# Score matmuls of the last stage over 32 rows in place of 128

**Trace summary.** One profiled execution on the slowest core, in us unless ns is written; L12 is line 12 of the kernel. 1 busy time (PEld: TensorE's weight loads), 2 busy tenths in 40 slices (PEclk: granted clock), 3 DMA queues, 4 the chain that ended last, 5 costly groups with the idle time before them and its releaser, 6 DMA issues.

```text
span 1874.0 us, 26477 instructions; the slowest of 8 cores (1859.7 to 1874.0 us)
## 1 busy us (share of the span) xinstructions
PE 1751.8 (93%) x9514; PEld 903.4 (48%) x9514; DVE 1804.8 (96%) x1911; ACT 1732.7 (92%) x2403; POOL 394.1 (21%) x569
## 2 busy tenths in 40 slices
PE   9999999999999999999999988888888888888889
PEld 6677666664444444444444445433333333333334
DVE  6889999998999999999999989999999999999998
ACT  7888888888999999999999969999999999999998
POOL 3373221002222122222222221101011010101111
PEclk8888999999999999999999999999999999999999
DMA  5000000002444344442443440000000000000000
GB/s 112 1 1 1 1 1 2 1 1 52 75 70 68 55 67 68 72 71 51 71 68 64 68 94 1 1 1 1 0 1 1 1 1 1 1 1 1 1 1 13
DMA packets 45307, 54.19 MB, mean 29 GB/s; under 512 B 4168, under 2 KB 43352, under 8 KB 45176
## 3 DMA queue, kind: packets, MB, share of 16 engines
q0 software_dynamic: 29328, 40.71, 13.3%
q1 hardware_dynamic: 15848, 11.79, 3.0%
HBM read 2.87 MB, written 0.59 MB: 2 GB/s over the span
## 4 chain that ended last, share of the span: by engine, by line
PE 45%; ACT 29%; DVE 13%; issue 12%; POOL 0%; DVEq 0%; ACTq 0%
ACT ps L880 19%; PE ps L474 18%; PE ps L546 11%; PE ps L555 10%; DVE psum_p L965 7%; ACT p_third L880 4%; DVE negm L978 4%; ACT p_late L880 3%; PE ps L519 2%; ACT p_early L880 2%; PE ps L661 1%; PE ps L719 1%; DVE absd L927 1%; ACT p L817 1%; PE ps L694 1%
## 5 line engine op out<-in xcount | busy, mean ns | idle before, releaser
L978 DVE TENSOR_REDUCE negm<-ps 128x1 f32<-128x1024 f32 x648 | 740.8, 1216 | 10.6 <-PE ps L661 9.9
L661 PE MATMUL ps<-qs,th 128*128 128x512 f32 x1296 | 473.9, 447 | 102.3 <-ACT ps L880 63.4
L880 ACT ACTIVATE ps<-ps,negm 128x1024 f32<-128x1024 f32 x432 | 470.2, 1089 | 0.5
L817 ACT ACTIVATE p<-ps 128x1024 f32<-128x1024 f32 x432 | 411.3, 1027 | 26.4 <-PE ps L546 23.9
L965 DVE TENSOR_TENSOR psum_p<-p,psum_p 128x1536 f32<-128x1536 f32 (+1 forms) x286 | 429.9, 1557 | 5.1 <-ACT p L817 5.1
L927 DVE CUSTOM_DVE_ANT_1 absd<-ps,absd 128x920 f32<-128x920 f32 (+1 forms) x360 | 380.3, 1114 | 27.8 <-PE ps L474 25.6
L474 PE MATMUL ps<-psd,th 128*128 128x460 f32 (+3 forms) x1440 | 387.3, 414 | 2.7 <-DVE part L927 1.7
L546 PE MATMUL ps<-th,ph 98*128 98x512 f32 x1296 | 362.4, 414 | 2.0 <-DVE part L927 1.4
L661 PEld LDWEIGHTS ps<-qs,th 128*128 128x128 f32 x1296 | 192.9, 188 | 354.5 <-ACT ps L880 222.5
L765 ACT ACTIVATE absd<-ps 128x920 f32<-128x920 f32 (+1 forms) x360 | 328.4, 940 | 29.1 <-PE ps L474 14.8
L474 PEld LDWEIGHTS ps<-psd,th 128*128 128x128 f32 (+1 forms) x1440 | 258.8, 199 | 125.8 <-DVE part L927 61.0
(11 more groups left out here) (109 smaller groups left out, 955.5 us busy)
## 6 DMA issues: line engine op xcount, KB each, us to landing
q<-p POOLq DMA_DIRECT2D x138, 192.0 KB, 3.0
q<-p_more POOLq DMA_DIRECT2D x69, 192.0 KB, 3.0
x_sb<-x SPq DMA_DIRECT2D x9, 256.0 KB, 7.1
qs<-warm SPq DMA_DIRECT2D x12, 144.0 KB, 2.5
th<-warm SPq DMA_DIRECT2D x1, 1152.0 KB, 14.6
psd<-warm SPq DMA_DIRECT2D x1, 1152.0 KB, 19.9
qs<-warm SPq DMA_DIRECT2D x1, 1152.0 KB, 8.4
qs<-qk SPq DMA_DIRECT2D x12, 96.0 KB, 2.2
```

What stands on the lines that cost most here:

```text
L661: mm = nc.tensor.matmul(buffer(r)[:, c, :], th[:, t * 128:(t + 1) * 128], qs[:, at:at + BANK], start=True, stop=True)
L817: nc.scalar.activation(p_pair(pair)[:, j * 2 * BANK:(j + 1) * 2 * BANK], ps[:, bank:bank + 2, :].rearrange("p a n -> p (a n)"), ACT.Exp).t ...
L880: nc.scalar.activation(to, scores, ACT.Exp, bias=negm[:, s, n, j:j + 1], accum_out=ssum[:, s, n, j:j + 1]).then_inc(t_exp, 1)
L978: nc.vector.tensor_reduce(negm[:, s, n, j:j + 1], buffer(r).rearrange("p a n -> p (a n)"), AX.X, ALU.max, negate=True).then_inc(t_max, 1)
```

**Timings so far.**

| What | before |
|---|---|
| Time, median of 3 | 1875.75 us (1875.31 to 1876.68) |
| Profiled execution: its own time | 1876.12 us |
| Its span on the slowest core (core 2) | 1874.0 us |
| Spans of the eight cores | 1859.7 to 1874.0 us |
| TensorE (PE) busy | 1751.8 us (93%) |
| VectorE (DVE) busy | 1804.8 us (96%) |
| ScalarE (ACT) busy | 1732.7 us (92%) |
| 1300 to 1400 us: PE, DVE, ACT busy | 84.81, 98.96, 98.19 us |
| 1300 to 1400 us: granted TensorE clock | 1.00 |

**Task.**

```python
def _L0_conv_ref(x, ...):                          # N = 9216, 32 inner channels
    g, theta, phi = proj(Wg, bg), proj(Wt, bt), proj(Wp, bp)
    att = softmax(einsum('bcn,bcm->bnm', theta, phi), axis=-1)
    y = einsum('bnm,bcm->bcn', att, g)
    return einsum('bcn,oc->bon', y, Wo) + bo + x

def _L1_conv_ref(x, ...):                          # C = 64, q and k have 8 channels
    q = einsum('dc,bcn->bnd', Wq, xf) + bq
    k = einsum('dc,bcn->bdn', Wk, xf) + bk
    v = einsum('dc,bcn->bdn', Wv, xf) + bv
    attn = softmax(einsum('bnd,bdm->bnm', q, k), axis=-2)   # over n
    return einsum('bcm,bnm->bcn', v, attn) + x
```

**Modification.** The matmuls of `scores1` read rows 0 to 31 (D = 32) of both operands. The DMAs that zeroed rows 32 to 127 of `qs` are gone, and so are the semaphore `q_zero` and TensorE's wait for it.

```diff
@@ sync engine
-            def zero_rows(at, end):
-                return sp.dma_start(qs[D:K, at:end].bitcast(F32).rearrange("p (a n) -> p a n", n=128),
-                                    warm[0:K - D, :].unsqueeze(1).broadcast_to((K - D, (end - at) // 128, 128)))
-
-            for k, at in enumerate(range(FREED, N, QW)):
-                sp.wait_ge(p_summed, ZERO_EACH * (k + 1))
-                zero_rows(at, at + QW).then_inc(q_zero, 16)
             g = 2 * (B_UNITS // 2 - P_PAIRS) + 1
             sp.wait_ge(p_used, g + 1)
             sp.wait_ge(p_summed, g + 1)
             for u in range(2):
                 sp.wait_ge(q3_added[u], 16 * dma_sums(g - 1 + u))
-            zero_rows(4 * QW, FREED).then_inc(q_zero, 16)
-            zero_rows((THIRDS % 2) * 2 * QW, (THIRDS % 2 + 1) * 2 * QW).then_inc(q_zero, 16)
             sp.wait_ge(z_mm, THIRDS)
-            zero_rows((THIRDS - 1) % 2 * 2 * QW, ((THIRDS - 1) % 2 + 1) * 2 * QW).then_inc(q_zero, 16)
@@ tensor engine, scores1
-                if t == 0 and j == 0:
-                    pe.wait_ge(q_zero, 16 * ZEROS)
                 for c in range(2):
                     at = CHUNKS[j][c] * BANK
-                    mm = nc.tensor.matmul(buffer(r)[:, c, :], th[:, t * 128:(t + 1) * 128], qs[:, at:at + BANK],
+                    mm = nc.tensor.matmul(buffer(r)[:, c, :], th[0:D, t * 128:(t + 1) * 128], qs[0:D, at:at + BANK],
                                           start=True, stop=True)
```

More of the change, by code:

```diff
@@ L67, in attention_kernel @@
     P_SLOTS, P_PAIRS = 6, 3
-    FREED = 4 * QW + 2 * UW
     Z_PAIR = 2
     NORMALISE = (8, 14)
-    assert (N - FREED) % QW == 0
     TT = T // THIRDS
@@ L74, in attention_kernel @@
     assert THIRDS * 2 * UW == N
-    ZERO_EACH = 28
-    ZEROS = (N - FREED) // QW + 3
     X1 = H // (2 * QW)
@@ L238, in attention_kernel @@
         wo_mm, x1_done = sem("wo_mm"), sem("x1_done")
-        q_zero, qk_mm, qk_hi_done, qk_done, k_in = (sem(n) for n in ("q_zero", "qk_mm", "qk_hi_done", "qk_done", "k_in"))
+        qk_mm, qk_hi_done, qk_done, k_in = (sem(n) for n in ("qk_mm", "qk_hi_done", "qk_done", "k_in"))
         q_in = [sem(f"q_in{k}") for k in range(X_SETS)]
```

**After the run.** Slower: a run takes 14.9% more time than it did.

The changed kernel took 2155.35 us (median of 9 runs) against 1875.99 us for the kernel before (10 runs). The ratio is 1.1485, with a 95% interval of 1.1466 to 1.1503: slower by about 279 us. The ratio leaves out runs in which cores of one die took some per cent longer at a lower clock than the others, such as one of 2216.14 us of the changed kernel.

What follows compares the result with a forecast made beforehand. The prediction had TensorE at a lowered clock replace VectorE as the last stage's bound: 160 us, with the clock low for two thirds of it, on top of an unchanged 1874 us, likeliest 2035 us, range 1872 to 2120.

Steps and rivals of the forecast that it cites:

- VectorE paced the last stage before: Last stage: VectorE sets the pace, its 648 chunk maxima idle for only 10.6 us in all.
- fewer rows shorten no matmul: Last-stage score matmuls: taking rows away saves no time; 512 columns took 414 ns over 98 rows, 447 over 128.
- the dropped zeroing and wait are worth about 1 us at most: Before the first scores: zeroing ran beside other work and q's moves end later, so dropping it gains about 1 us at most.
- the clock falls: Last stage: three quarters of the rows without data count as less activity, so TensorE's clock drops for much of it.
- the term for how long the clock stays low: Last stage: clock low for two thirds of the time, costing 160 us.
- the prediction's other term: Last stage, 324 pairs of chunks: some 240 us if the clock stays low throughout.
- the stated range: Whole kernel's time: 1872 to 2120 us, likeliest 2035, wide because the two cases lie apart.
- The 3.0 us that the prediction gave for two chunks: Last stage's steady state at the low clock: two chunks go from 2.26 to about 3.0 us, TensorE setting the pace.
- The prediction's strongest rival: Last stage: clock counts only whether matmuls run, stays 1.00, VectorE paces; 1874 us, the same; within 0.2% given 0.27.

**Why the direction was right and the size was not.**

The main cause, shown: score matmuls over 32 of the array's 128 rows let TensorE's granted clock fall from 1.00 to 0.50 for nearly the whole last stage. A score matmul takes 666 ns in place of 447. TensorE, which had idled between chunks, then sets the pace in VectorE's place, and the kernel takes 2155.35 us in place of 1875.99. With the row cut alone, the zeroing and its wait kept, it was 2146.67 us against 1863.55 for the kernel before on the same chip, so the dropped DMAs have no part in the loss that can be seen.

That VectorE paced the last stage before, and that fewer rows shorten no matmul: right. VectorE had idled 10.6 us before its 648 maxima. At the full clock a score matmul took 447 ns over 128 rows, 447 over 96 and 443 over 32. The Trainium skill says the same (TensorE: Matmul & The Clock Gate, section "Why this matters for your kernels": a single matmul over 32 rows takes the time of one over 128), and the traces agree at an equal clock.

That the dropped zeroing and wait are worth about 1 us at most: not contradicted, and nothing of it can be seen. On the cores with the full clock up to there, the first maximum started at 1090.1 and 1090.2 us before, and at 1089.8 and 1090.2 us after. The cores whose first maximum came by 1091.4 us ended at 2138.1 to 2139.9 us over 32 rows with the zeroing and at 2139.4 to 2142.0 us without.

That the clock falls: right, but it was a guess from a pause before the last stage, where the clock had fallen after TensorE had no matmul for a microsecond. The fall here is of another kind: TensorE was busy for 6.99 of the 8 us around it, and the kernel before kept its clock at 1.00 with 6.83. The Trainium skill (TensorE: Matmul & The Clock Gate, section "Part 1: The HAM clock gate") has the clock set by how busy TensorE has been of late; here it was at work for 98 to 100% of the stage's windows of 10 us and more at 0.50, and the measurement decides: busy time as the profile counts it didn't hold it.

The step that failed is the term for how long the clock stays low. The prediction took it to be low for two thirds of the stage, 160 us; nothing in the profile gave that share. On the slowest core the clock was at 0.50 from about 1109 us to nearly the end, and on each core there was one return before that, of some three and a half microseconds. So the prediction's other term, 240 us for a clock that is low throughout, was the one to take. It would have given some 2114 us, just under the upper end of the stated range, and was itself small by the ends of the stage. On one core (2139.4 us in place of 1860.8) the time from the first to the last chunk maximum grew by 276.8 us:

- The 492 chunks in the middle took 758.4 us in place of 573.1. That is 185.3 us more, 0.753 for two chunks, or 244 us over all 324 pairs, close to that term.
- The first 108 chunks lost 60.0 us, more for a pair than the middle. There stand most of the matmuls on zeros, and a group of three of them took 1.65 us in place of 0.83.
- The last 47 chunks lost 31.5 us. In most of that stretch a fill stands behind every chunk, in place of every second one.

The 3.0 us that the prediction gave for two chunks was near the measured 3.05 in part by luck: its own terms, 2.11 us, four score matmuls of 0.2 us more each and a fill of 0.4 more, add up to 3.3, and the stretches of 2.11 overlap in the timeline.

The prediction's strongest rival, a clock that asks only whether matmuls run and so stays at 1.00, is refuted: over 64 rows the kernel took 2140.66 us and over 96 rows 1974.69 us, in an otherwise unchanged program that took 1863.55 us over 128.

**What to carry to other kernels.**

Before cutting the rows of a matmul, look at whether they cost anything: here the rows of zeros were free in time, and they kept the clock up. A busy TensorE is not proof of a full clock, so read the granted clock of the stage before and after any change of a matmul's shape, and cost the lower level for the whole stage as a case of its own. Where cores of one run differ, set their spans beside their clocks: over 96 rows they lay within 4 us of one line, and that spoke for the clock without another kernel.

**What the runs showed of the hardware.**

- Zeros held the clock. In the kernel before, 96 of the 128 rows of `qs` were zero and the granted clock was 1.00; what counted was the rows that the matmuls and their weight loads took, not what `qs` held in them. Whether the matmuls or the loads count is not shown, as one edit cuts both; nor is it shown whether zeros in both operands would have done, as rows 32 to 95 of `th` still held values of the first attention.
- The mean clock over the whole kernel, by rows in the score matmuls: 0.744 to 0.758 for 32 (the change), 0.760 to 0.777 for 64, 0.889 to 0.979 for 96, and 0.981 to 1.000 for 128. Nearly all of the difference lies between 64 and 128.
- Over 96 rows the clock was not steady. It moved between its two levels, 1.00 and 0.50, mostly in stretches of tens to hundreds of microseconds, at different times on each core, though every core ran the same program (on core 1 it was 0.50 from 1300 to 1400 us, 1.00 from 1450 to 1500; on core 7 1.00 or nearly so until 1750).
- Much the same work can run at either level for long: with 32-row scores and more matmuls on zeros between them the clock was 1.00 from about 1120 to 1205 us on one core, fell, and was 0.50 to 0.64 in the 100 us windows after it. The mix was not quite the same: 156 matmul records on zeros to 89 of scores from 1130 to 1190 us, 96 to 87 from 1400 to 1500.
